# Recurrence of a two-layer decoder: side work moved to the turn of a block, and the coefficient decay moved to GpSimd

## The chip, the cores and the metric

The kernel runs on all 8 NeuronCores of one Trainium2 chip. The batch has 16 sequences of 128 tokens with 128 channels; every core computes the first stages for all 16 and the later ones for its own two. The metric is device microseconds of the slowest core: 568.96 us is the median of 3 runs (568.02 to 569.52). Engine names as in the profile: PE is TensorE, DVE VectorE, ACT ScalarE, POOL GpSimd, SP SyncE.

## The reference, cut to what matters

The change lies in one stage, a recurrence over the 128 tokens that the reference writes as a scan; per sequence b there is a 128x128 matrix W that is rewritten at every token:

```python
def _L0_xattn_ref(X, W_init):          # X: 16 x 128 x 128, W_init: 16 x 128 x 128
    lr = 1.0 / X.shape[-1]
    def step(W, x_t):
        pre = jnp.einsum('boi,bi->bo', W, x_t)
        y_t = jax.nn.sigmoid(pre)
        dW = jnp.einsum('bo,bi->boi', y_t, x_t) - (y_t ** 2)[..., None] * W
        return W + lr * dW, y_t
    _, m_traj = lax.scan(step, W_init, jnp.swapaxes(X, 0, 1))
    return jnp.swapaxes(m_traj, 0, 1)
```

Token t's output depends on token t-1's through the sigmoid, so the 128 steps are a chain.

## The kernel before, in words

The kernel never forms W. After s steps W is a sum of W_init times a product of decays (1 - lr y^2), and of outer products y x^T, each times the decays of the later steps. So it keeps, for a block of C = 8 tokens, the coefficients `CF` (row 0: the decay of everything older than the block; rows 1 to 8: the coefficient of each token's outer product), 128 partitions (output channel) by 16 sequences each, and gets `pre` of a token from inner products of the x's ("grams"). There are NBLK = 16 blocks, numbered 0 to 15; j = k % 2 picks one of two buffers, so "even" and "odd" blocks do different side work.

One **step** s of a block (loop at L977): DVE's scan (L991) forms `pre` of the next token in `PN`; ACT takes the sigmoid (L916), then lr y^2 into `sq` (L921) and a copy of y into `CF` (L922). DVE meanwhile multiplies y with the grams of the later tokens (L1003, `gt`), decays the waiting rows of `W` (L983, two instructions), adds (L1015, L1019), and last decays the coefficients so far with `decay(coefs(...))` (L1024 and L1026; the profile gives all decays the line of the lambda, L983, and tells them apart by the tile: `rec_CF` here, `rec_W` above). Each engine works in its program's order.

The **turn** from one block to the next: after the last decay, DVE forms `t0` (L962) and the reciprocal `RA` (L967); PE transposes the coefficients (L835), ACT copies them out (L910), PE multiplies them with the masked grams (L839, L840), and DVE adds both to the first `pre` of the new block (L971). POOL forms `U` (L771) from CF and RA, which PE transposes (L848) and ACT copies into `uTk` (L927), for the blocks after the next.

Side work of a pair of blocks. In even blocks PE computes two grams (L810, 384 and 256 columns), adds the block before (L858), and runs filler matmuls (`keep_clock`, L139, called from `beside_steps`: 8 matmuls of 128 columns after each of the steps 3 to 7). ACT copies the two grams out of PSUM in steps 1 and 2 (L932), and POOL multiplies them with the 0/lr matrix `same` (L759, L763, the masks). In the odd blocks 3 to 13 PE adds all older blocks (L817, L818, 32 instructions of L880, and L884), which DVE's next `t0` needs. POOL copies the 8 outputs into `YT` at the end of each block (L775), and ACT copies the next block's grams into `W` in step 3 (L903).

What sets the order is the code itself and hand-placed semaphores; no scheduler moves anything. In the step loop these are the places that the change touches:

```python
    if s == 0 and 0 < k < NBLK - 1:                  # L923, ACT
        act.wait_ge(ut_ready, k)
        nc.scalar.copy(uTk[:, 1 - j, :], utp[:]).then_inc(ut_kept, 1)
    if j == 0 and s in (1, 2):                       # L928, ACT
        nc.scalar.copy(graw[s - 1][:], gp[s - 1][:, 0:4 - s, :]).then_inc(gram_kept, 1)
```

Of the kernel before, what the change touches and what calls it, by code (L numbers as in the profile page):

```python
# [60 lines left out]
def decoder_program(nc, a, out):  # L61
    with ExitStack() as ctx:
# [472 lines left out]
        def recurrence(XTt, YT, more_loads):  # L535
# [23 lines left out]
            with ExitStack() as scope:  # L559
# [192 lines left out]
                def _(pool):  # L752
                    def slot(k, j):
                        if j == 0:


                            pool.wait_ge(gram_kept, k + 1)
                            need(pool, rp_ready, k // 2)
                            nc.gpsimd.tensor_tensor(gm[0][:], graw[0][:], same[:].unsqueeze(1).to_broadcast([P, 3, CB]),  # L759
                                                    ALU.mult).then_inc(masked_ready, 1)  # L760
                            pool.wait_ge(gram_kept, k + 2)
                            need(pool, rpb_ready, k // 2 + 1)
                            nc.gpsimd.tensor_tensor(gm[1][:], graw[1][:], same[:].unsqueeze(1).to_broadcast([P, 2, CB]),  # L763
                                                    ALU.mult).then_inc(masked_ready, 1)

# [39 lines left out]
                def _(pe):  # L805
# [22 lines left out]
                    def slot(k, j):  # L828
# [21 lines left out]
                        if j == 0:  # L850
                            if after_a_block:
                                transpose_u()
                            grams(k + 1, 1)
                            if after_a_block:

                                pe.wait_ge(t0_ready, k)
                                pe.wait_ge(ut_kept, k)
# [4 lines left out]
                                beside_steps(k, range(3, C))
# [27 lines left out]
                def _(act):  # L890
# [14 lines left out]
                    def slot(k, j):  # L905
                        first_block = k == 0
                        if not first_block:

                            act.wait_ge(ct_ready, k)
                            nc.scalar.copy(cTk[:, 1 - j, :], ctp).then_inc(ct_kept, 1)  # L910
                        for s in range(C):

# [10 lines left out]
                            if s == 0 and 0 < k < NBLK - 1:  # L923
# [12 lines left out]
                    blocks(act, slot)

                @block.vector
                def _(dve):
# [866 lines left out]
```

## Time and profile before

| what | value |
|---|---|
| median of 3 runs | 568.96 us |
| the profiled execution: its time, its span | 567.91 us, 566.1 us (core 2, the slowest) |
| spans of the 8 cores | 559.9 to 566.1 us |
| busy in the span | PE 477.5, DVE 415.5, ACT 378.9, POOL 143.5 us |
| recurrence | from 259.8 us to about 421.8 us of the span |
| granted TensorE clock of the core | mean 0.841 of full speed |

Inside the recurrence the engines take turns, so busy shares say little: DVE is busy three quarters of the time and POOL under a sixth. What counts is the step loop's own order, block by block, and so the timeline of single blocks is read below. A row of the timeline gives the start, the duration, engine, line, operation, `out<-in`, shapes, the count, and in brackets the idle time of the engine before it and what ended it.

### The profile page before, as it was taken

The page shows a single profiled execution, that of the slowest core. Times are in us where ns is not written, and L with a number is a line of the kernel's source. Part 1 is how long each engine was busy: PE and PEld are TensorE (multiplying, and loading weights), DVE is VectorE, ACT ScalarE, POOL GpSimd, SP SyncE. Part 2 cuts the span into 40 slices and gives each one's busy share as a digit, 9 for nine tenths or more (in the row PEclk, how much of TensorE's full clock was granted, in tenths as well). Part 3 has the DMA queues.
Part 4 walks back from the last instruction along what each step waited for, and adds up shares of the span by engine and source line. Part 5 has one row for each costly group of instructions (what it writes and reads, how often), then busy time and mean ns, then how long its engine had stood idle before and what let it go on. Part 6 is the DMA issues. An engine that isn't in the chain of part 4 may idle for free. (4 is left out here: it accounts for less than half of the span.)

```text
span 566.1 us, 10335 instructions; the slowest of 8 cores (559.9 to 566.1 us)
## 1 busy us (share of the span) xinstructions
PE 477.5 (84%) x2515; PEld 371.4 (66%) x2515; DVE 415.5 (73%) x2014; ACT 378.9 (67%) x1376; POOL 143.5 (25%) x181
## 2 busy tenths in 40 slices
PE   5999999999999999862577977877779279898896
PEld 3777888888888887661365765766664146555794
DVE  1799888989899998465686787777767776353765
ACT  2699999999999999523554554555554537383762
POOL 0244334433443325131112012111103760000000
PEclk8899999999999999976575576566679669788999
DMA  8770000000000000254012112222000000000000
GB/s 173 203 224 1 1 1 2 1 2 0 2 0 2 1 2 1 61 186 116 5 45 85 45 46 79 64 56 89 0 2 1 0 2 0 1 1 1 1 1 11
DMA packets 9124, 21.44 MB, mean 38 GB/s; under 512 B 2508, under 2 KB 5384, under 8 KB 8296
## 3 DMA queue, kind: packets, MB, share of 16 engines
q1 hardware_dynamic: 8984, 20.25, 13.0%
q10 hardware_dynamic: 80, 0.52, 0.4%
q8 instruction: 21, 0.34, 0.3%
q14 instruction: 39, 0.32, 0.2%
HBM read 19.79 MB, written 0.19 MB: 35 GB/s over the span
## 5 line engine op out<-in xcount | busy, mean ns | idle before, releaser
L394 ACT ACTIVATE a_P<-a_E,a_least 128x128 f32<-128x128 f32 x256 | 99.9, 395 | 0.0
L241 POOL TENSOR_TENSOR a_P<-a_P,a_rl 128x512 f32<-128x512 f32 x64 | 66.7, 1042 | 122.4 <-DVE a_rl L485 122.4
L492 DVE CUSTOM_DVE_ANT_0 a_E<-a_sp,causal 128x128 f32<-128x128 f32 x256 | 58.0, 283 | 0.5 <-PE a_sp L146 0.5
L916 ACT ACTIVATE rec_YC<-rec_PN 128x32 f32<-128x32 f32 x128 | 29.8, 233 | 42.5 <-DVE rec_PN L991 26.9
L444 DVE TENSOR_TENSOR a_ZL<-a_zp,a_ZH 128x512 fp32r<-128x512 f32 x57 | 39.5, 692 | 17.7 <-ACT a_ZH L380 15.9
L139 PE MATMUL rec_np<-still 128*128 128x128 bf16 x344 | 34.7, 274 | 18.3 <-ACT rec_YC L916 17.9
L394 ACT ACTIVATION_READ_ACCUMULATOR a_P<-a_E,a_least 128x1 f32 x256 | 49.1, 192 | 0.0
L511 DVE TENSOR_TENSOR a_PTL<-a_tp,a_PTH 128x512 fp32r<-128x512 f32 x64 | 43.6, 682 | 3.2 <-ACT a_PTH L420 3.0
L139 PEld LDWEIGHTS rec_np<-still 128*128 128x128 bf16 x344 | 28.0, 124 | 25.2 <-issue 13.3
L523 DVE TENSOR_TENSOR a_OL<-a_op,a_OH 128x512 fp32r<-128x512 f32 x64 | 43.6, 681 | 1.0 <-ACT a_OH L426 1.0
L426 ACT CAST a_OH<-a_op 128x512 fp32r<-128x512 f32 x64 | 37.8, 590 | 6.0 <-PE a_op L146 3.1
L983 DVE SCALAR_TENSOR_TENSOR rec_CF<-rec_sq,rec_CF 128x16 f32<-128x16 f32 (+7 forms) x128 | 34.6, 270 | 7.2 <-ACT rec_sq L921 7.0
L329 PE MATMUL a_tp<-ident,a_P 128*128 128x128 f32 x256 | 38.5, 272 | 0.7 <-POOL a_P L241 0.7
L991 DVE TENSOR_TENSOR_SCAN rec_PN<-rec_YC,rec_W 128x64 f32<-128x64 f32 x112 | 31.5, 281 | 9.0 <-ACT rec_YC L916 8.9
L420 ACT CAST a_PTH<-a_tp 128x512 fp32r<-128x512 f32 x64 | 37.8, 591 | 0.3 <-PE a_tp L329 0.3
L329 PEld LDWEIGHTS a_tp<-ident,a_P 128*128 128x128 f32 x256 | 31.7, 141 | 9.3 <-POOL a_P L241 1.5
L880 PEld LDWEIGHTS rec_rp<-rec_GF,rec_UT 128*128 128x128 f32 x192 | 35.6, 287 | 0.0
L880 PE MATMUL rec_rp<-rec_GF,rec_UT 128*128 128x16 f32 x192 | 35.1, 331 | 0.0
L380 ACT CAST a_ZH<-a_zp 128x512 fp32r<-128x512 f32 x57 | 33.4, 586 | 1.5 <-PE a_zp L146 1.4
L921 ACT ACTIVATE rec_sq<-rec_YC 128x16 f32<-128x16 f32 x128 | 29.4, 230 | 4.1
L144 PE MATMUL a_op<-a_PTH,a_XSH 128*128 128x512 f32 x64 | 30.8, 481 | 0.3 <-DVE a_PTL L511 0.2
L771 POOL TENSOR_TENSOR rec_U<-rec_CF,rec_RA 128x128 f32<-128x128 f32 x14 | 6.4, 455 | 96.4 <-DVE rec_RA L967 96.4
(332 smaller groups left out, 1346.3 us busy)
## 6 DMA issues: line engine op xcount, KB each, us to landing
rec_GW<-gstore SPq DMA_DIRECT2D x15, 512.0 KB, 4.1
DWT<-in_dwT SPq DMA_DIRECT2D x1, 1664.0 KB, 9.7
GP<-in_gpT SPq DMA_DIRECT2D x1, 1664.0 KB, 10.9
UP<-in_upT SPq DMA_DIRECT2D x1, 1664.0 KB, 14.7
CTXT<-in_ctxT SPq DMA_DIRECT2D x1, 1024.0 KB, 8.8
XT<-in_xT SPq DMA_DIRECT2D x1, 768.0 KB, 11.2
rec_UT<-rec_uTk SPq DMA_DIRECT2D x12, 64.0 KB
CTXT<-in_wk ACTq DMA_DIRECT2D x1, 512.0 KB, 6.2
```

The source lines that it names most:

```text
L139: nc.tensor.matmul(bank_ap, still[:, 0:P], still[:, 0:columns], start=True, stop=True)
L241: nc.gpsimd.tensor_tensor(Pb[:, n % 3], Pb[:, n % 3], rl[:, n % 2, :].unsqueeze(2).to_broadcast([P, HU, S]), ALU.mult).then_inc(pn_ready, 1)
L329: ins = nc.tensor.transpose(tp[n % 2][:, h, :], Pb[:, n % 3, h, :], ident[:])
L394: ins = nc.scalar.activation(Pb[:, n % 3, h, :], Eb[:, n % 2, h, :], ACT.Exp, scale=-1.0, bias=least[:, n % 2, h:h + 1], accum_out=total[: ...
L420: nc.scalar.copy(PTH[:, n % 2], tp[n % 2][:]).then_inc(pth_ready, 1)
L426: nc.scalar.copy(OH[:, n // 4 % 2, :, n % 4, :], op[n % 2][:]).then_inc(oh_ready, 1)
L444: nc.vector.tensor_tensor(ZL[:, m // 4 % 2, m % 4], z_bank(m)[:], ZH[:, m // 4 % 2, m % 4].bitcast(F32), ALU.subtract).then_inc(zl_ready, 1)
L492: ins = nc.vector.tensor_tensor_reduce(Eb[:, n % 2, h, :], sp[n % 2][:, h, :], nmask[:], 1.0, MOST, ALU.add, ALU.min, accum_out=least[:, n ...
L511: nc.vector.tensor_tensor(PTL[:, n % 2], tp[n % 2][:], PTH[:, n % 2].bitcast(F32), ALU.subtract).then_inc(ptl_ready, 1)
L523: nc.vector.tensor_tensor(OL[:, n // 4 % 2, :, n % 4, :], op[n % 2][:], OH[:, n // 4 % 2, :, n % 4, :].bitcast(F32), ALU.subtract).then_in ...
L880: ins = nc.tensor.matmul(rp[:, b, :], UT[:, b, :], GF[:, C * k + C:C * k + 3 * C, b], start=False, stop=False, skip_group_check=True)
L983: decay = lambda to, src, m: nc.vector.scalar_tensor_tensor(to, square.to_broadcast([P, m, B]), 1.0, src, ALU.subtract, ALU.mult, reverse0 ...
```

## The change

- POOL: the decay of the coefficients in steps 0 to 6 moves from DVE to POOL, as two instructions for each step: `beta = 1 - sq` (128x16), and a product of beta with the rows so far (128x16 to 128x112). DVE keeps the decay of step 7 and now waits there for POOL's. ACT's `sq` waits, as before, for the decay of two steps earlier.
- The masks: one for each block, behind `U` at the turn, where both stood in the even block.
- The copies of the grams out of PSUM and of the next block's grams into `W`: at the end of each block's ACT program, where they stood in steps 1, 2 and 3.
- The copy of the outputs into `YT`: on ACT at the turn, where POOL had it.
- The copy into `uTk`: behind step 1, where it stood behind step 0.
- PE: both grams behind L858 in the even block, and the filler after steps 4 to 7 only.

PE's queue in an even block, from the turn to the first filler, before:

```order
L835 MATMUL rec_ctp<-ident,rec_CF 128x128 [waits rec_cy_ready,rec_fin_ready]
L839 MATMUL rec_ctp<-rec_gm,rec_cTk 128x32 [waits rec_ct_kept,rec_masked_ready]
L840 MATMUL rec_np<-rec_gm,rec_cTk 128x96
L810 MATMUL rec_gp<-XTt 128x384 [waits rec_gram_kept]
L848 MATMUL rec_utp<-ident,rec_U 128x128 [waits rec_ut_kept,rec_u_ready]
L810 MATMUL rec_gp<-XTt 128x256 [waits rec_gram_kept]
L858 MATMUL rec_rp<-rec_gm,rec_uTk 128x16x8 [waits rec_ut_kept,rec_t0_ready]
L139 MATMUL rec_np<-still 128x128 [waits rec_y_ready,rec_rest_ready]
```

The same place in the changed kernel (L848, L852, L853 are the old L835, L839, L840; L858 is the old L848; L867 the old L858; L822 the old L810):

```order
L848 MATMUL rec_ctp<-ident,rec_CF 128x128 [waits rec_cy_ready,rec_fin_ready]
L852 MATMUL rec_ctp<-rec_gm,rec_cTk 128x32 [waits rec_ct_kept,rec_masked_ready]
L853 MATMUL rec_np<-rec_gm,rec_cTk 128x96
L858 MATMUL rec_utp<-ident,rec_U 128x128 [waits rec_ut_kept,rec_u_ready]
L867 MATMUL rec_rp<-rec_gm,rec_uTk 128x16x8 [waits rec_ut_kept,rec_t0_ready]
L822 MATMUL rec_gp<-XTt 128x256 [waits rec_gram_kept]
L822 MATMUL rec_gp<-XTt 128x384 [waits rec_gram_kept]
L139 MATMUL rec_np<-still 128x128 [waits rec_y_ready,rec_rest_ready]
```

The transpose of U now stands directly behind the products of the turn, and the grams stand between L867 and the filler.

POOL's queue over two blocks (even, then odd) before, all of it:

```order
L759 TENSOR_TENSOR rec_gm<-rec_graw,rec_same 128x384 [waits rec_rp_ready,rec_gram_kept]
L763 TENSOR_TENSOR rec_gm<-rec_graw,rec_same 128x256 [waits rec_rpb_ready,rec_gram_kept]
L771 TENSOR_TENSOR rec_U<-rec_CF,rec_RA 128x128 [waits rec_ut_ready,rec_cy_ready,rec_ra_ready]
L775 COPY YT<-rec_YC 128x128 [waits rec_y_ready]
L771 TENSOR_TENSOR rec_U<-rec_CF,rec_RA 128x128 [waits rec_ut_ready,rec_cy_ready,rec_ra_ready]
L775 COPY YT<-rec_YC 128x128 [waits rec_y_ready]
```

POOL's queue in the changed kernel, the end of one block and the first step of the next:

```order
L773 TENSOR_SCALAR rec_beta<-rec_sq 128x16 [waits rec_sq_ready]
L777 TENSOR_TENSOR rec_CF<-rec_beta,rec_CF 128x96 [waits rec_beta_ready,rec_fin_ready,rec_cy_ready]
L773 TENSOR_SCALAR rec_beta<-rec_sq 128x16 [waits rec_sq_ready]
L777 TENSOR_TENSOR rec_CF<-rec_beta,rec_CF 128x112 [waits rec_beta_ready,rec_fin_ready,rec_cy_ready]
L784 TENSOR_TENSOR rec_U<-rec_CF,rec_RA 128x128 [waits rec_ut_ready,rec_cy_ready,rec_ra_ready]
L763 TENSOR_TENSOR rec_gm<-rec_graw,rec_same 128x256 [waits rec_rpb_ready,rec_gram_kept]
L773 TENSOR_SCALAR rec_beta<-rec_sq 128x16 [waits rec_sq_ready]
L777 TENSOR_TENSOR rec_CF<-rec_beta,rec_CF 128x16 [waits rec_beta_ready,rec_fin_ready,rec_cy_ready]
```

Six instructions for a pair of blocks have become 32: fourteen for the decays of each block, one U and one mask.

The diff, cut to its core:

```diff
 @block.gpsimd
+def mask(g):
+    width = 3 - g % 2
+    pool.wait_ge(gram_kept, g + 1)
+    ...
+    nc.gpsimd.tensor_tensor(gm[g % 2][:], graw[g % 2][:], same[:].unsqueeze(1).to_broadcast([P, width, CB]),
+                            ALU.mult).then_inc(masked_ready, 1)
 def slot(k, j):
-    if j == 0:
-        ...                       # both masks, L754 to L764
+    if k == 0:
+        mask(0)
+    for s in range(C - 1):
+        kept = coefs(j, slice(0, s + 1)) if s else coefs(1 - j, slice(0, 1))
+        pool.wait_ge(sq_ready, C * k + s + 1)
+        nc.gpsimd.tensor_scalar(beta[:, s % 2], sq[:, s % 2], -1.0, 1.0, ALU.mult, ALU.add).then_inc(beta_ready, 1)
+        need(pool, cy_ready, C * k + s)
+        need(pool, fin_ready, C * k + s)
+        pool.wait_ge(beta_ready, (C - 1) * k + s + 1)
+        nc.gpsimd.tensor_tensor(coefs(j, slice(0, s + 1)), beta[:, s % 2].unsqueeze(1).to_broadcast([P, s + 1, B]),
+                                kept, ALU.mult).then_inc(fin_ready, 1)
     ...                           # U, as before
-    pool.wait_ge(y_ready, C * k + C)
-    nc.gpsimd.tensor_copy(YT[:, C * k:C * k + C, :], fresh(j, slice(0, C))).then_inc(yt_ready, 1)
+    if k < NBLK - 2:
+        mask(k + 1)
 @block.tensor
-    beside_steps(k, range(3, C))
+    beside_steps(k, range(4, C))
 @block.scalar
     if not first_block:
         act.wait_ge(ct_ready, k)
         nc.scalar.copy(cTk[:, 1 - j, :], ctp).then_inc(ct_kept, 1)
+        keep_y(k - 1)
     for s in range(C):
         ...
-        if s == 0 and 0 < k < NBLK - 1:
+        if s == 1 and 0 < k < NBLK - 1:
             ...                   # the copy into uTk
-        if j == 0 and s in (1, 2):
-            ...                   # the copies of the grams
-        if s == 3 and k + 1 < NBLK:
-            keep_next(k + 1, 1 - j)
+        if s == 1 and k == 0:
+            keep_gram(0)
+    if k < NBLK - 1:
+        keep_gram(k + 1)
+        keep_next(k + 1, 1 - j)
 @block.vector
-    need(dve, cy_ready, pair)
-    if s:
-        dve.wait_ge(fin_ready, pair)
-        decay(coefs(j, slice(0, s + 1)), coefs(j, slice(0, s + 1)), s + 1).then_inc(fin_ready, 1)
-    else:
-        decay(coefs(j, slice(0, 1)), coefs(1 - j, slice(0, 1)), 1).then_inc(fin_ready, 1)
+    if s == C - 1:
+        dve.wait_ge(cy_ready, pair)
+        dve.wait_ge(fin_ready, pair)
+        decay(coefs(j, slice(0, C)), coefs(j, slice(0, C)), C).then_inc(fin_ready, 1)
```

## Rows read from the trace of the kernel before

**Rows 1.** Timeline (start us, duration us), line L971: first `pre` of blocks 1, 2, 5, 6, 15.

```profile
271.36 0.18 DVE L971 TENSOR_TENSOR rec_PN<-rec_ctp,rec_t 128x16 f32<-128x16 f32 x1 [1.20 <-PE rec_ctp L839]
...
280.30 0.18 DVE L971 TENSOR_TENSOR rec_PN<-rec_ctp,rec_t 128x16 f32<-128x16 f32 x1 [1.21 <-PE rec_ctp L839]
...
311.61 0.19 DVE L971 TENSOR_TENSOR rec_PN<-rec_ctp,rec_t 128x16 f32<-128x16 f32 x1 [1.40 <-PE rec_ctp L839]
...
321.68 0.19 DVE L971 TENSOR_TENSOR rec_PN<-rec_ctp,rec_t 128x16 f32<-128x16 f32 x1 [0.82 <-PE rec_ctp L839]
...
414.67 0.19 DVE L971 TENSOR_TENSOR rec_PN<-rec_ctp,rec_t 128x16 f32<-128x16 f32 x1 [1.30 <-PE rec_ctp L839]
```

**Rows 2.** Timeline of block 4 (even), ACT, POOL and DVE in its steps 0 and 1.

```profile
302.22 0.27 ACT L927 COPY rec_uTk<-rec_utp 128x128 f32<-128x128 f32 x1 [1.19 <-PE rec_utp L848]
...
303.44 0.99 POOL L759 TENSOR_TENSOR rec_gm<-rec_graw,rec_same 128x384 f32<-128x384 f32 x1 [3.56 <-ACT rec_graw L932]
303.53 0.95 DVE L983 SCALAR_TENSOR_TENSOR rec_CF<-rec_sq,rec_CF 128x32 f32<-128x32 f32 x1
```

**Rows 3.** Timeline of block 1 (odd, without far products): steps 0, 1, 5, 6, 7.

```profile
272.09 0.26 ACT L927 COPY rec_uTk<-rec_utp 128x128 f32<-128x128 f32 x1
...
272.93 0.17 DVE L983 SCALAR_TENSOR_TENSOR rec_CF<-rec_sq,rec_CF 128x16 f32<-128x16 f32 x1
273.01 0.28 DVE L991 TENSOR_TENSOR_SCAN rec_PN<-rec_YC,rec_W 128x64 f32<-128x64 f32 x1
...
277.20 0.23 ACT L921 ACTIVATE rec_sq<-rec_YC 128x16 f32<-128x16 f32 x1
277.21 0.25 DVE L983 SCALAR_TENSOR_TENSOR rec_CF<-rec_sq,rec_CF 128x96 f32<-128x96 f32 x1
...
277.41 0.29 DVE L991 TENSOR_TENSOR_SCAN rec_PN<-rec_YC,rec_W 128x64 f32<-128x64 f32 x1
...
278.31 0.29 DVE L983 SCALAR_TENSOR_TENSOR rec_CF<-rec_sq,rec_CF 128x128 f32<-128x128 f32 x1 [0.44 <-ACT rec_sq L921]
278.64 0.29 DVE L962 TENSOR_TENSOR rec_t<-rec_rp,rec_CF 128x128 f32<-128x128 f32 x1
```

**Rows 4.** POOL's groups by form: count, busy us and mean ns, idle before.

```profile
L620 POOL TENSOR_TENSOR rec_prod<-XTt 128x112 f32<-128x112 f32 x1 | 0.4, 423 | 2.2 <-ACT XTt L684 2.2
L623 POOL TENSOR_TENSOR rec_prod<-XTt 128x16 f32<-128x16 f32 x1 | 0.2, 225 | 0.0
L609 POOL MEMSET rec_CF<- 128x16 f32 x1 | 0.1, 119 | 0.0
L1115 POOL TENSOR_TENSOR rstd<-rstd,half 128x2 f32<-128x2 f32 x4 | 2.8, 700 | 65.9 <-DVE rstd L1571 65.9
```

**Rows 5.** POOL's timeline in the first stage: a product that waits for POOL's own cast.

```profile
21.63 0.61 POOL L227 CAST a_XSH<-X 128x512 fp32r<-128x512 f32 x1 [20.53 <-DMA X<-in_x]
22.32 1.28 POOL L232 TENSOR_TENSOR a_XSL<-X,a_XSH 128x512 fp32r<-128x512 f32 x1
```

**Rows 6.** PE's timeline in the even blocks 4 and 6: L858, filler, turn; the grams.

```profile
302.83 0.64 PE L858 MATMUL rec_rp<-rec_gm,rec_uTk 128*128 128x128 f32 x2
...
306.33 3.91 PE L139 MATMUL rec_np<-still 128*128 128x128 bf16 x32 [0.22 <-ACT rec_YC L916]
...
310.03 0.42 PE L835 MATMUL rec_ctp<-ident,rec_CF 128*128 128x128 f32 x1
...
321.89 1.54 PE L810 MATMUL rec_gp<-XTt 128*128 128x384 f32 x2
...
323.44 1.06 PE L810 MATMUL rec_gp<-XTt 128*128 128x256 f32 x2
```

**Rows 7.** Timeline: DVE's `t0` at the end of block 5 (odd, with far products).

```profile
320.41 0.29 DVE L962 TENSOR_TENSOR rec_t<-rec_rp,rec_CF 128x128 f32<-128x128 f32 x1 [0.88 <-PE rec_rp L884]
```

**Rows 8.** Windows: us, busy of PE, PEld, DVE, ACT, POOL, then granted clock, DMA.

```profile
313.00:314.00 1.00, 1.00 (x7) 1.00 (x7) 0.40 (x4) 0.46 (x3) 0.00 (x0) 0.50 0.00 0
...
333.00:334.00 1.00, 1.00 (x12) 1.00 (x11) 0.99 (x8) 0.79 (x6) 0.00 (x0) 1.00 0.00 0
```

More of the change, by code:

```diff
@@ L732, in recurrence @@
                 sq = lsb("sq", [P, 2, B])
+                beta = lsb("beta", [P, 2, B])
+                beta_ready = s_("beta_ready")
                 gt = lsb("gt", [P, 2, C - 2, B])
@@ L752, in _ @@
                 def _(pool):
-                    def slot(k, j):
-                        if j == 0:
[L757 to L764, printed above, removed]
+                    def mask(g):
+                        width = 3 - g % 2
+                        pool.wait_ge(gram_kept, g + 1)
+                        if g % 2 == 0:
+                            need(pool, rp_ready, g // 2)
+                        else:
+                            need(pool, rpb_ready, g // 2 + 1)
+                        nc.gpsimd.tensor_tensor(gm[g % 2][:], graw[g % 2][:], same[:].unsqueeze(1).to_broadcast([P, width, CB]),
+                                                ALU.mult).then_inc(masked_ready, 1)
+                    def slot(k, j):
+                        if k == 0:
[9 more added lines that the diff above has]
+                                                    kept, ALU.mult).then_inc(fin_ready, 1)
                         if k < NBLK - 2:
@@ L820, in _ @@
                     w0x(slice(0, 2 * C)).then_inc(rpb_ready, 1)
+                    grams(0, 0)
                     def beside_steps(k, steps):
@@ L852, in slot @@
                                 transpose_u()
-                            grams(k + 1, 1)
                             if after_a_block:
@@ L859, in slot @@
                                                  start=False, stop=True, skip_group_check=True).then_inc(rpb_ready, 1)
+                            grams(k + 1, 1)
+                            if k < NBLK - 2:
+                                grams(k + 2, 0)
+                            if after_a_block:
                                 pe.wait_ge(rest_ready, RESTS * k + 1)
-                                beside_steps(k, range(3, C))
+                                beside_steps(k, range(4, C))
                             return
@@ L895, in _, with keep_gram, keep_y @@
                     nc.scalar.copy(GB[:], gbp[:, NEXT:NG]).then_inc(gb_kept, 1)
+                    def keep_gram(g):
+                        act.wait_ge(gram_ready, g + 1)
+                        need(act, masked_ready, g - 1)
+                        nc.scalar.copy(graw[g % 2][:], gp[g % 2][:, 0:3 - g % 2, :]).then_inc(gram_kept, 1)
+                    def keep_y(k):
+                        act.wait_ge(y_ready, C * k + C)
+                        nc.scalar.copy(YT[:, C * k:C * k + C, :], fresh(k % 2, slice(0, C))).then_inc(yt_ready, 1)
                     def keep_next(k, j):
```

8 lines of the change are left out of this document (1 added, 7 removed).

## The prediction

> **What bounds the kernel now.** I read the cores first (all within 1.1% of each other, so one core stands for all), then the recurrence block by block in the timeline, since its 128 steps are a chain and averages over engines hide who is late. From the first `pre` of block 2 to that of block 15 lie 414.67 - 280.30 = 134.37 us, seven even and six odd blocks with their turns [rows 1]. Three things set their length.
>
> Even blocks: ACT stands 1.19 us in front of the copy into `uTk`, which waits for PE's transpose behind the large gram, and the sigmoid of step 1 is queued behind it; then POOL's mask (0.99 us) lies over a decay of CF, which takes 0.95 us against 0.17 alone [rows 2, 3]. Odd blocks at low clock: `t0` waits 0.88 us for PE's products of the older blocks [rows 7], and block 5 with its turn is 321.68 - 311.61 = 10.07 us [rows 1]. Block 1 has none of these: from its first `pre` to `t0` 278.64 - 271.36 = 7.28 us [rows 1, 3], with DVE issuing back to back. The clock changes between the levels 1.2 and 2.4 GHz inside the stage (0.50 and 1.00 in the windows) [rows 8].
>
> **The change part by part.** *Decays.* In block 1 the decays of CF in steps 0 to 5 cost DVE between 272.93 to 273.01 = 0.08 us and 277.21 to 277.41 = 0.20 us of issue each [rows 3], growing with the rows; the six together, by the starts of the next scans, 0.77 us. (Step 6's decay lies in a wait for ACT.) Without them the chain is 7.28 - 0.77 = 6.51 us. Now step 7's decay waits for POOL. Before, scan 6 starts at 277.41 and the last decay at 278.31; 0.20 earlier would be 278.11. POOL: `sq` of step 6 ends at 277.20 + 0.23 = 277.43 [rows 3]; 0.08 to reach POOL, taken as that between two dependent instructions of its own (21.63 + 0.61 to 22.32), which comes a second time [rows 5]; `beta`; the product of 112 columns 0.423 [rows 4]; 0.04 back, as from the last decay to `t0`. `beta` has no row: a memset of that size is 0.119, a two-input product 0.225 [rows 4]; I take 0.20, nearest to the product, as it reads a tile. 277.43 + 0.08 + 0.20 + 0.08 + 0.42 + 0.04 = 278.25, 0.14 late: 6.65 us. In the steps before, POOL needs 0.20 + 0.08 + 0.23 to 0.39 + 0.08 = 0.6 to 0.75 us against a step of 0.6 to 0.9, so it keeps up, barely.
>
> *The shared memory side.* The stalled decay reads two tiles in SBUF, and ended 0.05 us after the mask did [rows 2]; L1003 (`gt`) is such an instruction too, in steps 0 to 5. At no collision this costs 0; if each of the six waited for a whole product of POOL it would be 0.225 + 0.26 + 0.29 + 0.32 + 0.35 + 0.39 = 1.83 us for a block (ends of rows 4, the rest between them). By the starts in block 1, `gt` comes 0.47 us after a sigmoid and POOL's product 0.85 to 1.2 us after it, with the next `gt` at 1.2 to 1.4, so they mostly miss each other: I take 0.15, and 6.8 us for a block that only this chain bounds. The Trainium skill says the same in "GPSIMD Engine Reference", section Specifications: GpSimd's SBUF interfaces are shared with VectorE and contend with VectorE instructions that have two SBUF inputs. It speaks against the change, and the stall above agrees; taken for every step it is the third rival below.
>
> *ACT and masks.* The copy into `uTk` now comes behind step 1, 0.73 us after 272.09, so it ends about 0.99 + 0.73 = 1.72 us after the first `pre` [rows 1, 3]; the transpose, now in front of the grams, is done by then, and DVE's scan 1 covers it. The copies of the grams (up to 0.47 us), of the next block's grams (0.25) and of `YT` fall into ACT's waits at the turn, about 1 us each for the transposed coefficients and for L971: cost nothing; without that cover up to 1 us a block. POOL's U and mask (0.46 + 0.99) end some 2.0 us after `t0`, before the first `gt` of the new block. So even blocks lose both stalls.
>
> *PE, what is late next.* In an even block L858 waits for `uTk` (302.22 + 0.27, start 302.83, so 0.34 after it) [rows 2, 6]: 1.72 + 0.34 = 2.06. Behind it come L858 (issue 0.43), the grams (0.86 and 1.34 at 1.2 GHz; the rows' 1.06 and 1.54 hold 0.2 of drain) and four fillers, 32 matmuls. The fillers before took 3.91 us with short waits [rows 6]; back to back at 0.107 each 3.43. That is 2.06 + 0.43 + 0.86 + 1.34 = 4.7, and 8.1 us with the fillers, while the last decay would be through at 6.5: at 1.2 GHz PE's filler, not the chain, now ends the even block. The next `pre` is 311.61 - 310.03 = 1.58 after the transpose [rows 1, 6]: 9.7 us a block with its turn. With the fillers half at 2.4 GHz 4.7 + 1.7 + 0.9 = 7.3, or 8.9 us; all at 2.4 GHz the chain, 6.8 + 1.65 = 8.45. I take 8.95, since a dense stretch as this (2.06 to 8.1) was followed or accompanied by a rise in most even blocks (nine raised stretches between 283 and 411 us, one of them in the window from 333) [rows 8].
>
> Odd blocks: the far chain at 1.2 GHz stays 10.07, whatever DVE does [rows 1, 7]; at 2.4 GHz for its first third the chain bounds, 8.45. Mean 9.25.
>
> *Sum.* 7 x 8.95 + 6 x 9.25 = 118.2, against 134.4: 16.2 us. Blocks 1 and 15 gain 0.5 each; in block 0 the mask stands in front of POOL's first decay and ACT's `sq` waits for that, which eats the gain to 0.3. Together 17.4 us. Of the profiled execution 567.91 - 17.4 = 550.5; the median of the runs shown is 1.05 above that execution: 551.5 us.
>
> **Rivals.** *Low clock throughout.* 7 x 9.7 + 6 x 10.07 = 128.3, gain 6 + 1.3: 561.5 us. For it: block 4 and the far chain from 313 ran wholly at 0.50 [rows 6, 8]; against: others didn't. *Full clock wherever it counts.* 13 x 8.45 = 109.9, gain 25.8: 543 us. PE's work is denser than before, but the 16-column products followed at 0.50 here [rows 8].
>
> *Every `gt` waits for POOL.* 1.83 more a block, 8.5 + 1.65 = 10.15: 13 x 10.15 = 132, gain 2.4, blocks 1 and 15 lose 1.2 each: 569 us, no change; half of it 558. The overlap of the mask speaks for it, the order of starts against.
>
> *POOL sets the pace, slower.* ACT's `sq` waits for the decay of two steps earlier, DVE's last decay for all. If POOL's `beta` costs as much as its power of 128x2 (0.700 us [rows 4]), a step of POOL is 0.7 + 0.08 + 0.32 + 0.08 = 1.18, the last decay starts at 0.8 + 8.2 = 9.0, and a block with its turn is 11.0: even blocks equal, odd ones 1.5 longer, blocks 1 and 15 2.1: + 13, 582 us. It decides from a `beta` of about 0.55 us on. Against it: a power is no multiply-add, and the plain products of that size take a third.
>
> In "GPSIMD Engine Reference", opening section, the Trainium skill calls GpSimd the wrong choice for elementwise arithmetic, VectorE being about twice as fast. POOL's 0.423 for 112 columns against DVE's 0.25 for 96 agrees [rows 3, 4]; the rule would price the moved decays at twice their DVE time, which here lies beside DVE and not in its queue.
>
> **How the numbers follow.** Forecast (clock raised for part of the stage, few collisions) 0.52; full clock 0.14; low clock 0.13; `gt` waits 0.13 (a third of it with no change); POOL's pace 0.08. The range 542 to 564 us holds the first three and half of the fourth. What can be told from no change is 0.3%, 1.7 us: faster 0.88, within it 0.04, slower 0.08.
>
> **What would show it.** In the new profile: POOL's `beta` near 0.20 us and its product of 112 columns near 0.42; DVE's last decay waiting for POOL by 0.1 to 0.2 us; no idle time of ACT in front of the copy into `uTk` in even blocks; `gt` at its old 0.16 to 0.31 us; in even blocks the transpose of the coefficients starting behind fillers, with DVE or ACT idle; odd blocks between 8.4 and 10.1 us. Wrong it would be if steps of 0.6 to 0.9 us became longer than 1 us, or if POOL's product and `gt` lay over each other in each step.

## Result, and the profile after

The changed kernel takes 549.93 us (median of 4 runs, 547.40 to 551.19), the kernel before in the same series 569.05 us: ratio 0.966 [0.962, 0.970], 19 us faster. Every ratio here is against the kernel before in the same series. Times and ratios leave out the executions in which the cores of one die ran slower at a lower granted clock. The time came out 1.6 us from the forecast, but by luck, through errors that cancel: the chain of steps gained almost nothing where 0.5 us a block was reckoned, the turns of the blocks and their waits gained more than was reckoned.

The profiled execution took 551.19 us (core 1, span 549.4 us). From its page: busy time of the engines, and POOL's groups of `beta` and of the product (busy us, mean ns | idle before).

```profile
PE 457.2 (83%) x2459; PEld 351.4 (64%) x2459; DVE 398.1 (72%) x1902; ACT 384.9 (70%) x1392; POOL 196.2 (36%) x388
...
L777 POOL TENSOR_TENSOR rec_CF<-rec_beta,rec_CF 128x16 f32<-128x16 f32 (+6 forms) x112 | 36.0, 321 | 19.4 <-POOL rec_beta L773 19.3
...
L773 POOL TENSOR_SCALAR rec_beta<-rec_sq 128x16 f32<-128x16 f32 x112 | 23.9, 213 | 26.0 <-ACT rec_sq L944 23.3
```

POOL has 53 us more, DVE only 17 us less. Timeline, first `pre` of blocks 1, 2, 5, 6 and 15, which answer [rows 1]:

```profile
274.43 0.19 DVE L993 TENSOR_TENSOR rec_PN<-rec_ctp,rec_t 128x16 f32<-128x16 f32 x1 [1.21 <-PE rec_ctp L852]
...
283.51 0.19 DVE L993 TENSOR_TENSOR rec_PN<-rec_ctp,rec_t 128x16 f32<-128x16 f32 x1 [1.21 <-PE rec_ctp L852]
...
310.04 0.18 DVE L993 TENSOR_TENSOR rec_PN<-rec_ctp,rec_t 128x16 f32<-128x16 f32 x1 [1.54 <-PE rec_ctp L852]
...
318.94 0.19 DVE L993 TENSOR_TENSOR rec_PN<-rec_ctp,rec_t 128x16 f32<-128x16 f32 x1 [1.21 <-PE rec_ctp L852]
...
397.26 0.19 DVE L993 TENSOR_TENSOR rec_PN<-rec_ctp,rec_t 128x16 f32<-128x16 f32 x1 [1.03 <-PE rec_ctp L852]
```

From block 2 to block 15 it is 397.26 - 283.51 = 113.75 us, where it was 134.37. Outside that stretch little changes: block 1 with its turn is 283.51 - 274.43 = 9.08 us (before 8.94), block 0 is 0.26 us longer and block 15 equal: 20.2 us gained in the whole recurrence of these two executions.

Timeline of block 6 (even): the turn into it and steps 0 and 1, the place of [rows 2]:

```profile
318.22 1.00 POOL L763 TENSOR_TENSOR rec_gm<-rec_graw,rec_same 128x384 f32<-128x384 f32 x1
...
319.77 0.30 DVE L1025 TENSOR_TENSOR rec_gt<-rec_GW,rec_YC 128x96 f32<-128x96 f32 x1
...
320.39 0.26 ACT L950 COPY rec_uTk<-rec_utp 128x128 f32<-128x128 f32 x1
```

The mask ends before the first `gt` starts, and the copy into `uTk` has no bracket: both stalls of the even block are gone. The end of the same block, steps 5 to 7, answers [rows 3] and [rows 4]:

```profile
324.45 0.20 DVE L1037 TENSOR_TENSOR rec_W<-rec_W,rec_gt 128x32 f32<-128x32 f32 x1
...
324.54 0.23 ACT L944 ACTIVATE rec_sq<-rec_YC 128x16 f32<-128x16 f32 x1
...
324.75 0.29 DVE L1013 TENSOR_TENSOR_SCAN rec_PN<-rec_YC,rec_W 128x64 f32<-128x64 f32 x1
324.86 0.20 POOL L773 TENSOR_SCALAR rec_beta<-rec_sq 128x16 f32<-128x16 f32 x1
...
325.24 0.42 POOL L777 TENSOR_TENSOR rec_CF<-rec_beta,rec_CF 128x112 f32<-128x112 f32 x1 [0.17 <-POOL rec_beta L773]
...
325.79 0.29 DVE L1005 SCALAR_TENSOR_TENSOR rec_CF<-rec_sq,rec_CF 128x128 f32<-128x128 f32 x1 [0.75 <-ACT rec_CF L945]
...
326.11 0.29 DVE L984 TENSOR_TENSOR rec_t<-rec_rp,rec_CF 128x128 f32<-128x128 f32 x1
```

The scan starts 0.30 us after the addition of its own row (L1037, which writes what it reads). The last decay waits for POOL's product, which ends at 325.66, 0.13 before it (the bracket names ACT's copy of step 7, which this decay does not wait for). From the scan to the last decay it is 1.04 us, where [rows 3] had 0.90.

Windows of 3.6 us around two turns (1.6 us before the first `pre` to 2 us behind it; columns as in [rows 8]), into blocks 5 and 6 of the kernel after, then the turn into block 5 of the kernel before:

```profile
308.44:312.04 3.60, 3.15 (x30) 2.99 (x28) 2.05 (x14) 2.10 (x10) 1.99 (x6) 0.95 0.02 5
317.34:320.94 3.60, 1.94 (x7) 1.35 (x8) 2.21 (x14) 2.01 (x11) 2.18 (x6) 0.50 0.37 151
```

```profile
310.01:313.61 3.60, 3.15 (x18) 2.89 (x15) 1.74 (x12) 0.94 (x5) 0.80 (x2) 0.50 0.02 5
```

In the same stretch of 3.60 us PE is busy 3.15 us in both kernels, but after has 30 matmuls in it and before 18: 2.4 GHz against 1.2 GHz for nearly all of it. All seven turns into an odd block after block 1 are at 0.95 or 1.00 now; before, those into blocks 3, 7, 11 and 15 were at 0.85 to 0.94 and the other three at 0.50. The turns into even blocks stay at 0.50 in both. No `t0` of an odd block waits for PE's products of the older blocks any more, as it did in [rows 7].

### The profile page after: what moved, and what is told of

Its sections match the earlier page's. It is cut to its first block and busy times, and to the rows that moved or that the text cites. A ratio compares the mean times of both kernels' runs of the same rounds, so it can differ in the third digit from the quotient of the medians.

```text
span 549.4 us, 10336 instructions; the slowest of 8 cores (540.0 to 549.4 us)
## 1 busy us (share of the span) xinstructions
PE 457.2 (83%) x2459; PEld 351.4 (64%) x2459; DVE 398.1 (72%) x1902; ACT 384.9 (70%) x1392; POOL 196.2 (36%) x388
## 5 line engine op out<-in xcount | busy, mean ns | idle before, releaser
L939 ACT ACTIVATE rec_YC<-rec_PN 128x32 f32<-128x32 f32 x128 | 29.8, 233 | 34.6 <-DVE rec_PN L1013 23.7
L777 POOL TENSOR_TENSOR rec_CF<-rec_beta,rec_CF 128x16 f32<-128x16 f32 (+6 forms) x112 | 36.0, 321 | 19.4 <-POOL rec_beta L773 19.3
L1135 POOL TENSOR_TENSOR rstd<-rstd,half 128x4 f32<-128x4 f32 (+1 forms) x8 | 7.1, 892 | 75.0 <-DVE rstd L1591 66.0
L773 POOL TENSOR_SCALAR rec_beta<-rec_sq 128x16 f32<-128x16 f32 x112 | 23.9, 213 | 26.0 <-ACT rec_sq L944 23.3
L139 PEld LDWEIGHTS rec_np<-still 128*128 128x128 bf16 x288 | 22.4, 119 | 10.4 <-issue 5.0
L139 PE MATMUL rec_np<-still 128*128 128x128 bf16 x288 | 24.7, 256 | 3.0 <-ACT rec_YC L939 3.0
L1005 DVE SCALAR_TENSOR_TENSOR rec_W<-rec_sq,rec_W 128x16 f32<-128x16 f32 (+4 forms) x176 | 25.9, 188 | 1.5 <-ACT rec_sq L944 0.8
```

The lines of the kernel that those rows point to most:

```text
L139: nc.tensor.matmul(bank_ap, still[:, 0:P], still[:, 0:columns], start=True, stop=True)
L777: nc.gpsimd.tensor_tensor(coefs(j, slice(0, s + 1)), beta[:, s % 2].unsqueeze(1).to_broadcast([P, s + 1, B]), kept, ALU.mult).then_inc(fin ...
```

## Theories

**Theory.** (1) A decay of CF between the addition and the scan costs DVE almost nothing, since the scan has to wait for the addition anyway. (2) PE's new order (both grams behind the transpose of `U` and L867) removed ACT's stall and, by the denser work that follows, lets the clock up at the turns into odd blocks. (3) The masks' new place at the turn saves the collisions with DVE. **Rivals.** The prediction's own step: the decays are worth 0.77 us a block. The place of ACT's copy into `uTk`, not PE's order, removed the stall. The place of the masks makes no difference once the decays are on POOL.

The runs in one table, with the 95% interval behind the ratio; the last three columns are in us, from the profiled execution of each: first `pre` of block 2 to that of block 15, and the means of an even and an odd block with its turn.

| kernel | us | ratio to before | blocks 2-15 | even | odd |
|---|---|---|---|---|---|
| before | 569.05 | 1 | 134.37 | 11.06 | 9.49 |
| after | 549.93 | 0.9661 [0.9624, 0.9698] | 113.75 | 8.62 | 8.90 |
| e1_decay_dve | 549.31 | 0.9683 [0.9665, 0.9701] | 115.52 | 8.86 | 8.91 |
| b2_pool_decay | 569.61 | 1.0021 [1.0005, 1.0038] | 135.31 | 10.87 | 9.87 |
| b3_pe_order | 556.43 | 0.9782 [0.9757, 0.9807] | 120.77 | 9.60 | 8.93 |
| e6_utk0 | 550.07 | 0.9684 [0.9664, 0.9705] | 113.4 | 8.58 | 8.89 |
| e7_mask_steps | 553.91 | 0.9756 [0.9735, 0.9777] | 116.63 | 8.97 | 8.98 |
| e4_no_filler | 558.46 | 0.9838 [0.9816, 0.9860] | 121.37 | 8.73 | 10.05 |
| e11_fill40 | 551.13 | 0.9691 [0.9669, 0.9713] | 114.57 | 8.74 | 8.89 |
| e2_split5 | 548.79 | 0.9657 [0.9638, 0.9677] | 112.96 | 8.66 | 8.73 |
| e8_best | 546.02 | 0.9614 [0.9599, 0.9628] | 111.67 | 8.47 | 8.73 |
| e9_odd16 | 547.06 | 0.9622 [0.9598, 0.9646] | 112.22 | 8.48 | 8.81 |
| e10_odd24 | 547.07 | 0.9629 [0.9609, 0.9648] | 110.63 | 8.32 | 8.73 |

## What the decays are worth

**e1_decay_dve**: the kernel after, all decays back on DVE.

```
-for s in range(C - 1):      # POOL: beta, product
+for s in range(0):
-if s == C - 1: decay(coefs 0..C)            # DVE
+decay(coefs 0..s+1) in every step s         # DVE, as before
```

> The changed kernel with all eight decays of the coefficients back on DVE (POOL keeps U and the masks). Theory: the decays cost DVE next to nothing, because the next scan waits until 0.30 us after the addition of its own row whether a decay stands between or not (0.30 to 0.36 before, 0.30 after: 0.06 + 0.06 + 0.03 + 0.03 + 0.04 + 0 = 0.22 us a block), and POOL's last product hands the last decay over 0.14 us late. So each undisturbed block is 0.08 us longer than in the changed kernel, block 0 about 0.4 shorter: 550 + 15 x 0.08 - 0.4 = 551 us, at most 0.3% from the changed kernel. Rival, the step of the prediction: 0.77 - 0.14 = 0.63 us a block saved by POOL, so 9 us slower than the changed kernel: 559.

Measured 549.31 us, no slower than the kernel after, as the theory had it (the intervals overlap). DVE's timeline in block 1, step 5:

```profile
276.77 0.20 DVE L1037 TENSOR_TENSOR rec_W<-rec_W,rec_gt 128x32 f32<-128x32 f32 x1
276.88 0.25 DVE L1005 SCALAR_TENSOR_TENSOR rec_CF<-rec_sq,rec_CF 128x96 f32<-128x96 f32 x1
277.07 0.29 DVE L1013 TENSOR_TENSOR_SCAN rec_PN<-rec_YC,rec_W 128x64 f32<-128x64 f32 x1
```

The scan again starts 0.30 us after the addition, with 0.25 us of decay between them. In steps 0 to 4 of this block the distance is 0.36, 0.37, 0.34, 0.33 and 0.34, against 0.30 in the kernel after: all six decays together are worth 0.2 us a block. The prediction's step (0.77 us) falls.

**b2_pool_decay**: the kernel before with the decays on POOL, nothing else; the masks stay in the even block, behind the decays of steps 1 and 2.

```
 # POOL, step s = 0..6:  beta = 1 - sq;  CF[0..s] = beta * CF
+if j == 0 and s == 1: mask gm[0]
+if j == 0 and s == 2: mask gm[1]
```

> The kernel before, with one part of the change alone: the decays of CF of steps 0 to 6 go to POOL (beta, then the product), the masks of an even block stand in POOL's queue behind the decays of steps 1 and 2, everything else stays. Theory (each scan follows the addition of its own row by 0.30 us whether a decay of CF stands between or not; in the kernel before the gaps were 0.36 to 0.30, so the decays are worth about 0.2 us a block, and POOL's hand-over takes back about as much): within 4 us of the kernel before, 565 to 571 us, and steps of block 1 shorter by 0.03 to 0.07 us each, no more. Rival, the step of the prediction (0.77 us a block off DVE, 0.14 given back): 15 blocks by 0.6 = 9 us faster, about 559 us, and 6.7 us or less from the first pre of block 1 to its t0.

569.61 us: no gain, rather 0.2% slower, as the theory had it. Timeline of block 2 (even), ACT, POOL and DVE; and `t0` at the end of block 3:

```profile
283.93 0.27 ACT L937 COPY rec_uTk<-rec_utp 128x128 f32<-128x128 f32 x1 [1.18 <-PE rec_utp L858]
...
285.31 0.99 POOL L768 TENSOR_TENSOR rec_gm<-rec_graw,rec_same 128x384 f32<-128x384 f32 x1
...
285.48 0.95 DVE L1013 TENSOR_TENSOR rec_gt<-rec_GW,rec_YC 128x64 f32<-128x64 f32 x1
...
301.69 0.29 DVE L972 TENSOR_TENSOR rec_t<-rec_rp,rec_CF 128x128 f32<-128x128 f32 x1 [0.70 <-PE rec_rp L894]
```

The stall in front of `uTk`, the mask over a DVE instruction (now `gt`, 0.95 us instead of 0.25) and the wait for far products are all still there, the last in five odd blocks. Steps clear of masks are 0.04 to 0.07 us shorter (0.94, 0.90, 0.88, 0.84 in block 1, with 1.01, 0.97, 0.92, 0.88 before), step 4 of an odd block longer (below), and block 1 to its `t0` is 7.37 us where it was 7.28. By itself this part of the change brings nothing.

**e2_split5**: the kernel after; POOL keeps steps 0 to 4, DVE takes 5, 6 and 7.

```
-for s in range(C - 1):      # POOL
+for s in range(5):
-if s == C - 1:              # DVE
+if s >= 5:
```

> The changed kernel with POOL decaying the coefficients in steps 0 to 4 only, DVE in steps 5 to 7. Theory: DVE's decays of steps 5 and 6 lie in waits it has anyway (for the row's addition, for ACT), and the last decay no longer waits for POOL: the gap from scan 6 to the last decay back from 1.04 to 0.90 us, 0.14 us a block x 16 = 2.2 us less than the changed kernel: 547.7. Rival: the hand-over costs nothing, as another engine (PE, ACT) ends the block: same as the changed kernel, 550.

The time alone doesn't separate it from the kernel after. The trace does: DVE's decays of steps 6 and 7, block 4:

```profile
306.17 0.26 DVE L1005 SCALAR_TENSOR_TENSOR rec_CF<-rec_sq,rec_CF 128x112 f32<-128x112 f32 x1
306.87 0.29 DVE L1005 SCALAR_TENSOR_TENSOR rec_CF<-rec_sq,rec_CF 128x128 f32<-128x128 f32 x1 [0.44 <-ACT rec_sq L944]
```

The last decay again waits 0.44 us for `sq`, as in [rows 3], not 0.75 for POOL: the hand-over is real, 0.14 us a block. But the rival holds in part: in blocks 6, 8, 10 and 12 the transpose starts 0.92, 0.52, 0.41 and 0.27 us behind `t0`, with PE's fillers in front of it until then, so that the earlier decay gains nothing there.

## What PE's order, the copy and the masks are worth

**b3_pe_order**: the kernel before; PE's grams behind the transpose and L858, ACT's copies of the grams (and so the masks) two steps later.

```
-grams(k, 0); transpose_u(); grams(k + 1, 1); L858
+transpose_u(); L858; grams(k, 0); grams(k + 1, 1)
-if j == 0 and s in (1, 2):  copy of gram out of PSUM   # ACT
+if j == 0 and s in (3, 4):
```

> The kernel before, with PE's order alone: both grams of an even block stand behind the transpose into utp and the product of the newer half (L858), where they stood in front of these; ACT's two copies of the grams go with them from behind steps 1 and 2 to behind steps 3 and 4, and so do POOL's masks. Decays stay on DVE, ACT's copy into uTk stays behind step 0. Theory: the wait of ACT in front of the copy into uTk (1.19 us) is PE's order, so step 0 of an even block falls from 1.80 to about 1.02 us: 7 by 0.78 = 5.5 us faster, about 562 to 563 us; the masks still lie over DVE's instructions, now in steps 4 to 6, and still cost about 1.2 us a block. Rival (the stall comes from the copy's place in ACT's queue): ACT waits as before, 568 us.

556.43 us, 12 us faster: twice what was expected, and the largest of the parts that were run alone. (The kernel after goes one step further: the gram of 384 columns that it computes in an even block k is that of block k + 2.) Block 4 (even), timeline, and the window at the turn into block 5:

```profile
302.21 0.26 ACT L925 COPY rec_uTk<-rec_utp 128x128 f32<-128x128 f32 x1
...
305.46 1.00 POOL L759 TENSOR_TENSOR rec_gm<-rec_graw,rec_same 128x384 f32<-128x384 f32 x1 [4.31 <-ACT rec_graw L930]
...
305.76 0.78 DVE L981 SCALAR_TENSOR_TENSOR rec_CF<-rec_sq,rec_CF 128x64 f32<-128x64 f32 x1
```

```profile
309.67:313.27 3.60, 3.13 (x30) 2.79 (x27) 2.72 (x17) 1.76 (x10) 0.80 (x2) 1.00 0.02 5
```

ACT's wait is gone though the copy stands where it stood: the step is 1.01 us instead of 1.80, as expected. The masks still collide (0.78 us for a decay of 0.22), a little less dearly. What was not expected is the clock: this window has 30 matmuls at 1.00, and the turns into odd blocks are at 0.94 to 1.00 all but the last (0.78). Odd blocks fall from 9.49 to 8.93 us, though nothing in them was edited. One difference in what PE does in front of those turns: in block 4 of the kernel before it stands idle for 1.63 us between L858 and the first filler (303.47 to 305.09); in b3 the grams lie there, and the first filler follows them without a wait (305.21). That this is what lets the clock up is argued, not shown: no run changed it alone, and the two pauses behind it in block 4 of b3 (0.68 and 0.90 us) did not lower the clock.

**e6_utk0**: the kernel after, the copy into `uTk` back behind step 0.

```
-if s == 1 and 0 < k < NBLK - 1:
+if s == 0 and 0 < k < NBLK - 1:
```

> The changed kernel with the copy into uTk back behind step 0 (PE keeps its new order, the transpose in front of the grams). Theory: the 1.19 us stall was PE's order; the transpose now ends 0.65 us after the first pre, before the copy could start at 0.73, so even blocks are unchanged, and odd blocks with far products, where the transpose stands behind two of them, lose up to 0.2 us: 550 to 551.5. Rival: the position of the copy is what removed the stall: 0.8 us in each of seven even blocks comes back, 556.

550.07 us and the same blocks: the copy's place is worth nothing here; with b3_pe_order, PE's order is what removed the stall.

**e7_mask_steps**: the kernel after, the masks back among the steps.

```
 # POOL, behind the product of step s
+if s == 1 and 0 < k < NBLK - 1: mask(k)
-if k < NBLK - 2: mask(k + 1)      # behind U, at the turn
```

> The kernel after, with the masks alone put back among the steps: the mask of gram k stands in POOL's queue behind the decay of step 1 of block k, where it stood at the turn. Theory: a mask of 0.99 or 0.72 us lies over DVE's instructions of two SBUF inputs and holds up POOL's next decays, 0.4 to 1.2 us a block as in the even blocks of the kernel before (1.76 and 1.32 us for steps that take 0.97 and 0.92 else): 6 to 15 us slower than the kernel after, 556 to 565 us. Rival (with the decays on POOL the mask's place makes no difference, the gain came from PE's order): within 2 us of the kernel after, about 550 us.

553.91 us, 0.9756 against 0.9661: 4 us slower than the kernel after by the medians and 5 by the ratios, under the 6 us that the theory had as its least; its trace shows 3.0 us more in the recurrence, the rest is not resolved by one execution. Block 4 (even), POOL and DVE:

```profile
302.52 0.99 POOL L763 TENSOR_TENSOR rec_gm<-rec_graw,rec_same 128x384 f32<-128x384 f32 x1
302.56 0.20 DVE L1037 TENSOR_TENSOR rec_W<-rec_W,rec_gt 128x32 f32<-128x32 f32 x1
302.69 0.23 DVE L1041 TENSOR_TENSOR rec_W<-rec_W,rec_gt 128x64 f32<-128x64 f32 x1
...
303.07 0.57 DVE L1025 TENSOR_TENSOR rec_gt<-rec_GW,rec_YC 128x64 f32<-128x64 f32 x1
```

`gt` takes 0.57 us instead of 0.25 and its step 1.21 instead of 0.88; in odd blocks, with the mask of 0.73 us, only 0.07 more. POOL made up the delay within the block. So the place matters, at less than before, because the mask starts 0.55 us earlier than the `gt` it meets. The two additions under the same mask keep their usual 0.20 and 0.23 us: they read `W` from PSUM, where `gt` reads both inputs from SBUF.

## What the clock and the fillers are worth

**e4_no_filler**: the kernel after without the 32 fillers of an even block.

```
-beside_steps(k, range(4, C))
+beside_steps(k, range(0))
```

> The changed kernel without the filler matmuls of the even blocks (those of the last block stay). Theory: the odd blocks are short because PE stays at the upper clock through the far products; without filler in front of them the clock is at 0.50 there, the products end 8.7 us after the first pre and an odd block with its turn is 10.07 us as in the kernel before, against 8.90: 6 x 1.17 = 7 us slower, 557, even blocks the same 8.6 or 0.1 longer. Rival: the shorter blocks come from DVE and ACT alone and the clock does not matter: 550; or the fillers held the even blocks up, as the prediction had it: faster, 548.

558.46 us. `t0` of block 5 (odd), and the window at the turn into block 3:

```profile
317.62 0.29 DVE L984 TENSOR_TENSOR rec_t<-rec_rp,rec_CF 128x128 f32<-128x128 f32 x1 [1.42 <-PE rec_rp L897]
```

```profile
288.68:292.28 3.60, 3.15 (x15) 2.89 (x15) 2.19 (x13) 1.82 (x9) 1.86 (x6) 0.50 0.02 5
```

Without them the turns into odd blocks are at 0.50 (three at 0.69 or 0.70), all six odd blocks wait 1.42 to 1.45 us for PE and take 10.05 us, as block 5 did before (10.07 [rows 1]). The fillers, and with them the clock, are worth 8.5 us by the medians and 10 us by the ratios in this kernel.

**e11_fill40**: 40 fillers in five groups, as before, instead of 32 in four.

```
-beside_steps(k, range(4, C))
+beside_steps(k, range(3, C))
```

> The kernel after with 40 fillers in an even block, in five groups from step 3 on as in the kernel before, where it has 32 in four. Theory of the prediction (at the low clock PE's fillers end the even block): 8 more at the low clock are 0.86 us in each block that ran at the low clock to its end; in the kernel after that was one of seven, so no more than 1 us, about 550.5 us; and where the clock rises earlier by them the blocks keep 8.5 us. Rival (the clock falls before the turn more often, since the fillers then spread over more of the block): back towards 8.9 to 9.7 us for an even block and 10.05 for an odd one, 553 us or more.

551.13 us, odd blocks 8.89: no measurable difference. So the 8 fillers fewer are not what changed the clock. b3_pe_order, which has 40 as well, points to the order in front of them.

## A version that is faster still

**e8_best**: as e2_split5, and the mask of block 0 behind POOL's decays of that block.

```
+for s in range(5): ...      # POOL
 if k == 0: mask(0)          # moved behind this loop
+if s >= 5: decay            # DVE
```

> The kernel after, with two edits: the decays of CF of steps 5 and 6 go back to DVE (POOL keeps steps 0 to 4), so that the last decay has POOL's last product two steps behind it; and the mask of block 0 stands behind POOL's five decays of that block, where it stood in front of them and ACT's square of step 2 waited 1.60 us for it. Theory: 0.14 us off each of 15 blocks and 1.2 us off block 0, 3.3 us faster than the kernel after, 546.5 us. Rival (the time that the last decay gives up is taken by PE's products at the turn, which come no earlier): only block 0 gains, 548.7 us.

546.02 us, in 5 runs between 545.60 and 546.53: a ratio 0.5% lower than that of the kernel after, about what the theory had. The intervals of the two ratios still touch (by 0.0004), so the times alone make it likely and no more; in the traces the recurrence, from DVE's first instruction to the last decay, is 138.8 us where the kernel after has 142.0. Block 0 of the kernel after, POOL and ACT, then POOL's mask in this one:

```profile
266.50 0.99 POOL L763 TENSOR_TENSOR rec_gm<-rec_graw,rec_same 128x384 f32<-128x384 f32 x1 [17.48 <-ACT rec_graw L914]
...
268.15 0.23 ACT L944 ACTIVATE rec_sq<-rec_YC 128x16 f32<-128x16 f32 x1 [1.60 <-POOL rec_CF L777]
```

```profile
268.07 0.99 POOL L763 TENSOR_TENSOR rec_gm<-rec_graw,rec_same 128x384 f32<-128x384 f32 x1
```

The step of 2.08 us behind that wait became 0.88; the mask now costs 0.66 us in step 5 (1.45 instead of 0.79). Block 0 ends 0.7 us earlier, where 1.2 was expected; the rest came in the blocks behind it.

**e9_odd16** and **e10_odd24**: e8_best with fillers behind the far products of odd blocks, 16 and 24.

```
 # PE, odd block, behind L897
+beside_steps(k, range(5, 7))      # e9;  range(5, C) in e10
```

> The best version so far (split of the decays 5/2 and the mask of block 0 later; 546.02 us), with 16 fillers of 128 columns added on PE behind the far products of each odd block (8 after the sigmoid of step 5, 8 after that of step 6). There PE stands 1.65 us idle at the low clock before it transposes the coefficients, and the turn takes 1.65 us where the even blocks' turn at full clock takes 1.29 us. Theory (the turn's extra 0.37 us is the clock alone, and PE's idle stretch before it lets it stay low): if the fillers raise the clock there, 7 by 0.37 = 2.6 us faster, 543.4 us. Rival (the clock stays at its low level over the odd turn, as in all odd blocks so far, and the fillers end before the last decay): 546 us, no change, and PE's turn still 1.65 us.

> As the run before, with 24 fillers in odd blocks, the last 8 after the sigmoid of step 7. Theory: at full clock they end before the last decay, 543.4 us. Rival: at the low clock the last 8 take 0.86 us and end behind the last decay (in the kernel after a block whose fillers ran at the low clock had its transpose 0.78 us behind t0), 0.3 to 0.8 us a block later: 548 to 551 us.

Neither gains in time: 547.06 and 547.07 us. The end of block 7 on PE, first in e9, then in e10 (with DVE's `pre`):

```profile
329.87 1.86 PE L139 MATMUL rec_np<-still 128*128 128x128 bf16 x16
332.03 0.48 PE L848 MATMUL rec_ctp<-ident,rec_CF 128*128 128x128 f32 x1 [0.30 <-DVE rec_CF L1008]
```

```profile
328.99 2.72 PE L139 MATMUL rec_np<-still 128*128 128x128 bf16 x24
331.50 0.39 PE L848 MATMUL rec_ctp<-ident,rec_CF 128*128 128x128 f32 x1
...
332.82 0.19 DVE L996 TENSOR_TENSOR rec_PN<-rec_ctp,rec_t 128x16 f32<-128x16 f32 x1 [1.24 <-PE rec_ctp L852]
```

In e9 the fillers end 0.30 us before the transpose, and the turn stays at the low clock (1.66 us from `t0` to `pre`): its rival holds, here and in all the blocks with such fillers but block 3. In e10 neither the theory nor the rival came true. The clock does rise, at all six turns behind such fillers (0.84 to 0.96), which the rival had not; but the fillers run up to the transpose, which starts 0.36 us behind `t0` (331.14), so that the turn still takes 1.68 us (1.51 to 1.75 in the six), where one at the full clock and not held up takes 1.29. The even blocks behind those turns are shorter, and the recurrence of the profiled execution is 1.0 us shorter than in e8_best, but the times show no gain.

## Why the prediction came out as it did

**The decays: the step that failed.** It took the time from a decay's start to the next scan's (0.08 to 0.20 us) as its cost [rows 3], 0.77 us a block. The scan's start is set by the addition, 0.30 us earlier; nearly all of the decay lay in that wait. The six are worth 0.2 us a block (e1_decay_dve), and so blocks 1 and 15 gained nothing where 0.5 us each stood.

**The hand-over was too small.** From the end of `sq` to the last decay 0.82 us were reckoned; it is 325.79 - 324.77 = 1.02. `beta` is 0.20 as taken and the product 0.42; missing were 0.10 between the two and 0.09 behind the product. The gap of 0.08 in [rows 5] was between two large instructions; here the second waits 0.17 (19.3 us for 111). That the decay still comes 0.14 us late, as was forecast (1.04 us from the scan where it was 0.90), is luck: the scan came 0.20 us less early than was reckoned, and the hand-over took 0.20 us more. The Trainium skill, "Perfetto Trace Analysis", section "GPSIMD Engine Instruction", advises to time GpSimd's instructions by the spacing of their starts and not by the reported duration. The trace agrees: `beta` is reported with 0.20 us, and the product starts 0.38 us after it.

**`gt` and POOL.** The 0.15 us for collisions were not paid: `gt` takes as long as with all decays on DVE. The groups of 64 columns (count, busy us, mean ns), of the kernel after and of e1_decay_dve:

```profile
L1025 DVE TENSOR_TENSOR rec_gt<-rec_GW,rec_YC 128x64 f32<-128x64 f32 x15 | 3.7, 250 | 0.0
```

```profile
L1025 DVE TENSOR_TENSOR rec_gt<-rec_GW,rec_YC 128x64 f32<-128x64 f32 x15 | 3.7, 246 | 0.0
```

The rival in which each `gt` waits for POOL fell, and so did POOL's pace. They do not miss each other, though: in the kernel after all 30 `gt` of 64 and of 80 columns in blocks 1 to 15 lie partly under a product of POOL. They start before it, and that spares them. Block 5 of the kernel after, where `gt` starts first, and block 5 of e8_best, where the product does:

```profile
312.58 0.25 DVE L1025 TENSOR_TENSOR rec_gt<-rec_GW,rec_YC 128x64 f32<-128x64 f32 x1
...
312.76 0.28 POOL L777 TENSOR_TENSOR rec_CF<-rec_beta,rec_CF 128x48 f32<-128x48 f32 x1 [0.17 <-POOL rec_beta L773]
```

```profile
309.71 0.28 POOL L775 TENSOR_TENSOR rec_CF<-rec_beta,rec_CF 128x48 f32<-128x48 f32 x1 [0.17 <-POOL rec_beta L771]
309.73 0.40 DVE L1025 TENSOR_TENSOR rec_gt<-rec_GW,rec_YC 128x64 f32<-128x64 f32 x1
```

In the second `gt` takes 0.40 us instead of 0.25 and ends 0.14 us after the product, much as it does after a mask. In the kernel after this happened to one `gt`, in block 0 (0.24 us instead of 0.22). So the rival's mechanism is real, and the order of the starts, which the prediction had set against it, is what kept it away. The Trainium skill ("GPSIMD Engine Reference", section Specifications) says that GpSimd's SBUF interfaces are shared with VectorE, with contention for VectorE instructions that have two SBUF inputs. The traces agree, under masks (`gt` 0.95 and 0.57 us) and under products (0.40 us).

The chain in sum is 7.17 to 7.26 us from `pre` to `t0` in blocks 2 to 14, where 6.8 was reckoned.

**The stalls of the even block** went as predicted, the one of `uTk` by PE's order; the new place of the copy, which the prediction named beside it, was no part of it (e6_utk0). (The 0.17 us set against the stalled decay of 0.95 is that of 16 columns; its own 32 take 0.18 when no mask lies over them.)

**PE's fillers and the clock: the other step that was off.** Even blocks were to be ended by fillers (8.95 us). Two of seven were: block 4, whose fillers ran at 1.2 GHz nearly to their end (mean 0.52), and block 6 by 0.3 us. PE and DVE in block 4, which answer [rows 6]:

```profile
305.41 3.58 PE L139 MATMUL rec_np<-still 128*128 128x128 bf16 x32
...
308.05 0.29 DVE L984 TENSOR_TENSOR rec_t<-rec_rp,rec_CF 128x128 f32<-128x128 f32 x1
...
308.83 0.28 PE L848 MATMUL rec_ctp<-ident,rec_CF 128*128 128x128 f32 x1
```

The fillers (3.58 us, 3.43 reckoned) end 8.1 us after the first `pre`, as was reckoned for the low clock; the transpose starts 0.78 us behind `t0`, where 0.02 is usual, and the block takes 9.17 us. In block 6 the transpose starts 0.31 us behind `t0`. In the other five even blocks the clock rose early enough, and the turn takes 1.28 to 1.32 us, not the 1.65 that was taken for it, which is that of a turn at the low clock (block 1: 1.66). In odd blocks the mean of both clocks was taken, 9.25 us; all six began at the full clock and take 8.90.

**The sum.** 13 blocks were 13 x 6.8 us of chain and 29.8 us of all else; they are 93.9 and 19.9. The chain was 5.5 us too short, the rest 9.9 us too long, and blocks 0, 1 and 15 gave back 0.4 where 1.3 were to be gained: 17.4 reckoned (its own terms make 17.5), 20.2 in the trace. That the total came so near is luck. The stages outside the recurrence differ between the two profiled executions too (it starts at 259.6 us before and at 262.4 after, in the other runs between), and so the spans differ by 16.7 us where the medians differ by 19.

**Left open.** What in PE's order lets the clock up (b3_pe_order). What the moves of ACT's copies to the turn are worth: no run has them alone, and b3_pe_order moves two of them, and the masks with them, by two steps. And a slow step: step 4 of the odd blocks 1 to 13 takes 1.00 to 1.02 us instead of 0.82 (0.93 in block 15), as DVE's decay of W starts 0.28 us behind `gt`, not 0.10. It is so in b2_pool_decay and e7_mask_steps too, where before and e1_decay_dve have a like step in every fifth block only (1.14 to 1.18 us in blocks 4, 9 and 14). Its place differs between kernels whose DVE programs differ in length; the cause was not tested. It costs about 1.3 us in all.

## What to carry to other kernels

Before an instruction is priced by the start of the next one, look at what the next one waits for: work that stands in the shadow of a dependence is nearly free (here 0.2 us of 0.77), and moving it to another engine adds a hand-over. A change in PE's order can be worth more than its stall where the clock hangs on it: read the granted clock at the places that others wait for, block by block, and price turns at both levels. Where instructions of two engines hold each other up, read which of them starts first, not only how long each is. And when one change has several parts, the total says little on any one of them; here 12 us of 19 came with the order of PE's queue and the copies and masks that follow it, and none with the decays that stand first in the list.

## What was not expected of the hardware

Two dependent GpSimd instructions of 16 to 112 columns lie 0.17 us apart (end to start), and a DVE instruction starts 0.13 us after the GpSimd product it waits for. A DVE scan that reads what an addition of 0.20 us writes starts 0.30 us after that addition's start, with an independent instruction of 0.25 us between them or with none. A `gt` (two inputs in SBUF) that starts under a mask or a product of GpSimd ends 0.04 to 0.14 us after it (285.48 + 0.95 against 285.31 + 0.99; 309.73 + 0.40 against 309.71 + 0.28); one that starts before the product keeps its 0.25 us, and so do additions that read one input from PSUM, even under a mask.
